# Four attention score matmuls issued as two pairs, the second pair between the transposes

### What is the reference?

```python
qh, k_rec, v_rec = ...                     # (batch, 16 heads, 512, 16)
scores = jnp.einsum('bhqd,bhkd->bhqk', qh, k_rec) / math.sqrt(d)
scores = scores * decay[None, None, :, :]  # or a causal mask, a causal mask with ALiBi, a relative bias, or nothing
attn = jax.nn.softmax(scores, axis=-1)
out = jnp.einsum('bhqk,bhkd->bhqd', attn, v_rec).transpose(0, 2, 1, 3).reshape(b, s, d)
return out @ W_o
```

### What does the change do?

The four scores of a quad are issued as two pairs. Each pair waits only for the two strips of the quad before that held its two banks, and counts the semaphore `scores_ready` once, so that VectorE waits for a pair and not for the four. The first pair keeps its place at the start of the step; the second stands between the transposes of heads 1 and 2 of the quad before. In quad 0, which has no transposes beside it, both pairs stand together.

```diff
+            def scores(n, pair):
+                g, i = divmod(n, NI)
+                kw = at.keys(n)
+                if n:
+                    nc.tensor.wait_ge(max_ready, 4 * (n - 1) + 2 * pair + 2)
+                for e in (2 * pair, 2 * pair + 1):
+                    rows, t = at.rows(4 * g + e)
+                    last = nc.tensor.matmul(bank(e)[:, 0:kw], at.q[rows, t, i * P:(i + 1) * P], at.k[rows, t, 0:kw],
+                                            start=True, stop=True)
+                last.then_inc(scores_ready, 1)
+
             for n in range(at.steps):
                 if n < at.quads:
-                    g, i = divmod(n, NI)
-                    kw = at.keys(n)
-                    if n:
-                        nc.tensor.wait_ge(max_ready, 4 * n)
-                    for e in range(4):
-                        ...
-                    last.then_inc(scores_ready, 1)
+                    scores(n, 0)
+                    if n == 0:
+                        scores(n, 1)
                 if 1 <= n <= at.quads:
                     for e in range(4):
+                        if e == 2 and n < at.quads:
+                            scores(n, 1)
                         nc.tensor.wait_ge(exp_ready, 4 * (n - 1) + e + 1)
...
-                    nc.vector.wait_ge(scores_ready, n + 1)
...
                     for e in range(4):
+                        if e % 2 == 0:
+                            nc.vector.wait_ge(scores_ready, 2 * n + e // 2 + 1)
```

More of the change, by code:

```diff
@@ L662, in out_part @@
                     done.then_inc(out_ready, 1)
+            def scores(n, pair):
[8 more added lines that the diff above has]
+                last.then_inc(scores_ready, 1)
             for n in range(at.steps):
                 if n < at.quads:
-                    g, i = divmod(n, NI)
-                    kw = at.keys(n)
-                    if n:
-                        nc.tensor.wait_ge(max_ready, 4 * n)
-                    for e in range(4):
-                        rows, t = at.rows(4 * g + e)
-                        last = nc.tensor.matmul(bank(e)[:, 0:kw], at.q[rows, t, i * P:(i + 1) * P], at.k[rows, t, 0:kw],
-                                                start=True, stop=True)
-                    last.then_inc(scores_ready, 1)
+                    scores(n, 0)
+                    if n == 0:
+                        scores(n, 1)
                 if 1 <= n <= at.quads:
                     for e in range(4):
+                        if e == 2 and n < at.quads:
+                            scores(n, 1)
                         nc.tensor.wait_ge(exp_ready, 4 * (n - 1) + e + 1)
```

### Where does the old version spend its time?

How to read it: one execution, slowest core, us unless ns; L and a number is a source line. 1 busy time by engine, 2 the same in 40 slices (tenths; PEclk the granted TensorE clock), 3 DMA queues, 4 the chain that set the end, 5 groups by cost and what they waited for, 6 DMA issues and landing times. The chain is left out here.

```text
span 9178.0 us, 101157 instructions
## 1 busy us (share of the span) xinstructions
PE 6911.1 (75%) x34480; PEld 3845.2 (42%) x34480; DVE 5402.5 (59%) x11664; ACT 3839.8 (42%) x9000; POOL 1489.2 (16%) x884
## 2 busy tenths in 40 slices
PE   7888888888866676767666666678888876677766
PEld 4444444444533333323232323245555544444444
DVE  5546545554667777777868787854554433444444
ACT  4435344443534544444545454442343233333333
POOL 0000000000023333333425242400000000000000
PEclk9999989999988888888889888889999987788888
DMA  1000000000000000000000000010000024444333
GB/s 53 3 6 3 6 3 3 6 3 6 3 29 3 3 3 3 5 0 5 0 5 0 5 0 5 0 47 7 6 5 8 8 58 114 113 115 113 97 99 99
DMA packets 174159, 242.28 MB, mean 26 GB/s; under 512 B 5504, under 2 KB 138752, under 8 KB 171776
## 3 DMA queue, kind: packets, MB, share of 16 engines
q1 hardware_dynamic: 173584, 234.82, 8.8%
HBM read 133.87 MB, written 101.45 MB: 26 GB/s over the span
## 5 line engine op out<-in xcount | busy, mean ns | idle before, releaser
L1300 POOL TENSOR_TENSOR arena<-arena 128x1024 f32<-128x1024 f32 x512 | 1205.3, 2355 | 1664.5 <-DVE arena L1366 1311.1
L801 ACT ACTIVATE arena<-arena 128x512 f32<-128x512 f32 (+3 forms) x2304 | 1392.6, 609 | 164.3 <-DVE arena L757 93.6
L1366 DVE TENSOR_TENSOR_SCAN arena<-psum,arena 128x512 f32<-128x512 f32 x1024 | 1197.5, 1219 | 0.0
L681 PE MATMUL psum<-const,arena 128*128 128x128 f32 x6912 | 1041.3, 290 | 102.2 <-ACT arena L788 73.5
L1245 PE MATMUL psum<-arena,const 128*128 128x512 f32 x2048 | 1019.8, 623 | 105.2 <-DVE arena L1341 66.5
L1286 ACT ACTIVATE psum<-arena 128x512 f32<-128x512 f32 x1024 | 706.9, 691 | 821.6 <-DVE arena L1366 821.5
L681 PEld LDWEIGHTS psum<-const,arena 128*128 128x128 f32 x6912 | 780.9, 146 | 570.5 <-ACT arena L801 310.8
L509 PE MATMUL psum<-arena 128*128 128x512 f32 (+5 forms) x1808 | 791.4, 588 | 76.9 <-DVE arena L530 29.2
L672 PE MATMUL psum<-arena 32*128 32x512 f32 (+6 forms) x4608 | 650.1, 566 | 183.8 <-DVE arena L760 124.9
L760 DVE CUSTOM_DVE_ANT_0 arena<-psum,edge 128x512 f32<-128x512 f32 (+3 forms) x1280 | 602.5, 527 | 240.3 <-PE psum L672 239.8
L788 ACT ACTIVATE arena<-psum 128x512 f32<-128x512 f32 (+3 forms) x1152 | 550.6, 482 | 276.0 <-PE psum L681 272.6
(11 more groups left out here) (175 smaller groups left out, 9127.7 us busy)
## 6 DMA issues: line engine op xcount, KB each, us to landing
rel_mid<-arena SPq DMA_DIRECT2D x32, 1026.0 KB, 8.0
arena<-rel_mid SPq DMA_DIRECT2D x32, 1024.0 KB, 5.5
rel_mid<-arena SPq DMA_DIRECT2D x32, 770.0 KB, 4.9
arena<-rel_mid SPq DMA_DIRECT2D x32, 768.0 KB, 4.3
rel_mid<-arena SPq DMA_DIRECT2D x32, 514.0 KB, 4.2
arena<-rel_mid SPq DMA_DIRECT2D x32, 512.0 KB, 4.2
x_sb<-x_mid SPq DMA_DIRECT2D x27, 512.0 KB, 3.8
x_mid<-acc_sb SPq DMA_DIRECT2D x24, 512.0 KB, 3.3
```

What stands on the lines that cost most here:

```text
L681: last = nc.tensor.transpose(ring_bank(s)[:, kb * P:(kb + 1) * P], at.t[:, (n - 1) % 2, e, kb * P:(kb + 1) * P], ident)
L801: nc.scalar.activation(strip, strip, ACT.Exp, scale=1.0 if at.mode == "decay" else -1.0, bias=at.nmx[:, 4 * (n % 2) + e:4 * (n % 2) + e + ...
L1300: nc.gpsimd.tensor_tensor(sc.hc[:, k % 4], sc.hs[:, k % 3], sc.c_all[:, k % 4].rearrange("p (o s) -> p o s", o=1).to_broadcast([P, NH, S]) ...
L1366: nc.vector.tensor_tensor_scan(sc.hs[:, m % 3, e], bank(2 + e), sc.dbx[:, m % 3, e], 0.0, ALU.mult, ALU.add).then_inc(scan_done, 1)
```

### How fast was the old version?

| what | value |
|---|---|
| time, median of three runs | 9176.88 us (9174.86 to 9177.65) |
| profiled execution, own time | 9179.78 us |
| its span | 9178.0 us |
| mean granted TensorE clock | 0.881 |
| TensorE (PE) busy | 6911.1 us, 75% |
| VectorE (DVE) busy | 5402.5 us, 59% |
| ScalarE (ACT) busy | 3839.8 us, 42% |

### Did it help?

Change in run time: +3.4%.

The change made the kernel slower: 9487.61 us median (9475.65 to 9498.87, four runs) against 9175.87 us for the kernel before beside it; the ratio is 1.0340 (95% interval 1.0322 to 1.0358), or 312 us.

What follows compares the result with a forecast made beforehand. Three engines take turns in the attentions, scores waiting for VectorE to read their banks (160 us at most to gain). 9177 less about 38, with a few us each way for starts and splitting, gave 9138 us, between 9060 and 9215.

Steps and rivals of the forecast that it cites:

- a few us may be lost to splitting the four matmuls: In the attentions' scores: no work is removed, and issuing the four matmuls as two pairs may cost a few us.
- the way to the other side: Pairs lose heads' overlap, second waits for an exponential: 0.1 us on each of 448 32-row steps, about 9222 us; slower 0.22.
- VectorE then still works on the first two strips, so mostly it doesn't starve: Second pair, issued later behind two heads' transposes: VectorE is still busy with the first two strips, so mostly no wait.
- About 38 us: Causal attentions, 512-key quad followed by 128: the first pair goes at once, saving 0.40 us waits at 96 quads.
- credited little, at the start of an attention: Starts of the 40 attentions: part of the 160 us wait, little credited because the first quad's exponentials may hold up what follows.
- 96 such places: Quads of 512 keys counted for the 38 us gain: three causal attentions, four groups, eight batches.
- In the decay attention nothing is gained: Decay attention: VectorE sets the pace, its next maxima beginning 0.04 us after its copies with scores already done; no gain.

### Why was the prediction wrong?

The prediction was 9138 us, between 9060 and 9215; the time was 9487.61 us, 3.4% above the kernel before.

**The step that failed: "a few us may be lost to splitting the four matmuls".** Four score matmuls of heads with 32 rows each fill the 128 rows of TensorE and run side by side. A pair issued apart takes as long as the four: 1.13 us against 1.14 for 512 keys. Two pairs with transposes between them therefore take twice the time, and the scores' busy time rose from 650.1 to 1179.0 us. This is the main cause, and it was isolated: with the old order and only a 0.19 us matmul over all 128 rows put between the second and third head, the scores were busy 1172.2 us and the kernel took 9710.63 us; with the same matmul ahead of the four heads, 644.3 us and 9215.96 us. With the two pairs put side by side again, all else of the change kept, the kernel took 9146.44 us. The Trainium skill, page "TensorE: Matmul & The Clock Gate", section "Part 3: Packing small matmuls — row/col tiling", says that matmuls on different 32-row strips run in the array at the same time and gives a speedup of 3.07 times for four of 32 rows and 512 columns. The trace agrees on the overlap (four in 1.14 us, two in 1.13); no run here issues one head alone, so the factor is not tested.

The prediction had named a lost overlap as the way to the other side, at an estimated 0.1 us a quad and 9222 us, and gave a slower kernel a chance of 0.22. There the mechanism was right and the size was off, and no row gave the 0.1 us: TensorE spent (1179.0 - 650.1) / 576, or 0.92 us, more on the scores of a quad on average, some of it at a lower clock, and 1.12 us more on a 32-row quad of 512 keys at the full clock. The timelines of the kernel before had the hint: 1.14 us for four 32-row heads and 1.99 for four 64-row heads is what two at a time instead of four at a time looks like.

**Not all of the 529 us (1179.0 less 650.1) came through, and part of the loss came with the clock.** TensorE had idle time in the 32-row attentions, which took some of the added work. Where the changed kernel had the full clock, its decay attention took 90.4 us, against 81.2 before at 0.98 (9.2 more, 74 us over eight batches by estimate), and block 1's attention 39.5, against 38.1 before at 0.91 (11 us for eight batches). Measured over the eight batches they lost 153.3 and 56.9 us. The rest, by this estimate about 125 of these 210 us, goes with the granted clock: the changed kernel's decay attentions ran at 0.84 to 1.00 where the kernel before had 0.96 to 0.98, and those of block 1 at 0.76 or 1.00 where it had 0.91 to 0.95. Block 3's ran at 0.70 to 0.82 where it had mostly 0.91 (77.9 us at 0.73, 60.3 before). With a third, unused head beside each pair the clock in these attentions was higher and the kernel took 9393.12 us, 1.021 of the one before in place of 1.034, though it did 832 matmuls more. Why the clock was lower with the pairs alone stays open. How much of the loss in blocks 2 and 3 is clock and how much is not was not separated.

**"VectorE then still works on the first two strips, so mostly it doesn't starve" was wrong.** Its waits for scores rose from 347 to 698 us in all. A strip is one head's scores. The second pair came behind 1.06 us of the first and the transposes of two heads, later than VectorE was done with two strips. There was little slack: in the step of the decay attention that the prediction read, the four heads' scores ended 0.03 us ahead of VectorE's copies.

**"About 38 us" from the waits before a quad of 128 keys did not come from there; that the finer waits gave 36 us is luck.** With the pairs put side by side again, each still waiting only for its own two strips, the kernel took 9146.44 us against 9182.51 before. TensorE's 0.40 us wait for the maxima did go, but the cycle of four quads did not get shorter by it. Timeline of the first causal attention with 64-row heads (L672 scores, L686 transposes), first in the kernel before, then with the pairs side by side (the number in brackets is the idle time ahead):

```profile
193.49 2.93 PE L672 MATMUL psum<-arena 64*128 64x384 f32 x8 [0.25 <-DVE arena L760]
...
198.53 1.99 PE L672 MATMUL psum<-arena 64*128 64x512 f32 x8 [0.51 <-DVE arena L760]
...
203.15 0.71 PE L672 MATMUL psum<-arena 64*128 64x128 f32 x8 [0.40 <-DVE arena L760]
...
214.54 1.99 PE L672 MATMUL psum<-arena 64*128 64x512 f32 x8
```

```profile
192.52 1.56 PE L672 MATMUL psum<-arena 64*128 64x384 f32 x8
...
195.35 1.99 PE L672 MATMUL psum<-arena 64*128 64x512 f32 x8
...
199.51 0.71 PE L672 MATMUL psum<-arena 64*128 64x128 f32 x8
...
202.16 0.63 PE L686 MATMUL psum<-const,arena 128*128 128x128 f32 x4 [0.48 <-ACT arena L794]
...
211.37 1.99 PE L672 MATMUL psum<-arena 64*128 64x512 f32 x8
```

From one quad of 512 keys to the next it is 16.01 us in the first and 16.02 in the second: TensorE no longer waits 0.40 us for VectorE, and waits 0.48 us for ScalarE's copy a little later. In the causal attentions of blocks 2 and 3 the last two cycles even grew by 0.05 and 0.09 us (14.26 to 14.31, 14.27 to 14.36). The gain stands where the prediction credited little, at the start of an attention: from the first scores to the first quad of 512 keys it was 10.1 us in this 64-row attention before, at a granted clock of 0.66, and 6.0 us with the pairs side by side, at 1.00 (the scores of the quad of 384 keys took 2.93 us and 1.56). Over eight batches the starts give 30.5 of the 30.6 us that this attention gained. Nor are there 96 such places: each causal attention has four groups, so three steps from 512 to 128 keys, 72 in all.

**"In the decay attention nothing is gained" held.** With the pairs side by side it took 653.8 us in all, 653.6 before.

**Not forecast: the changed kernel's gain where heads have 64 rows.** Two such heads fill the 128 rows, so a pair alone loses little (2.26 us for two pairs, 1.99 for the four), and that attention fell from 521.2 to 464.7 us. About 31 us of this lie at the starts, and about 20 in the cycles of four quads, which fell from 16.02 to 15.19 us: with the second pair between the transposes TensorE was busy 57.64 of 58.1 us. With the second pair between the transposes only there, and the pairs side by side elsewhere, the kernel took 9124.90 us, ratio 0.9940 to the one before.

### What carries over to other kernels?

Before splitting a run of small matmuls, ask how many rows each uses. Here two, three or four matmuls of 32 rows took the same 1.1 us side by side, and a matmul over all 128 rows between them, a transpose or one of 0.19 us, made the parts pay one after the other. To read it from a profile, compare how long a whole run of matmuls takes (one timeline line that merges n of them) for operands of different heights, not the mean of one record. A split is worth trying where each part still fills the rows, as for 64-row heads in pairs; elsewhere give each part its own wait and keep the parts side by side. And before a wait is counted as a gain, ask which wait comes next: here one of 0.40 us gave way to one of 0.48 us, and the cycle stayed as it was.

### What did the runs show of the hardware?

The granted clock stayed at the lower of its two levels while TensorE had no gap. Timeline of the changed kernel, an attention of block 1 (L672 score pairs, L689 transposes, L721 value matmuls):

```profile
4403.81 2.08 PE L672 MATMUL psum<-arena 32*128 32x512 f32 x4
...
4419.44 1.77 PE L721 MATMUL psum<-arena 128*32 128x256 f32 x16
4421.14 1.13 PE L672 MATMUL psum<-arena 32*128 32x512 f32 x4
```

From 4396.5 us to 4419.4 TensorE went from pair to transposes to pair without a wait, at a granted clock of 0.51, the lower level (1.2 GHz), and a pair took 2.08 us. Behind the first value matmuls of that attention a pair took 1.13 us, and from 4421.2 to 4442.7 us the clock was 1.00 (2.4 GHz). So an engine that is busy throughout was not an engine at full clock; with a third head that nobody reads beside each pair, the attentions of block 1 had 0.96 to 1.00.
